# Wdu loaded in pairs of tiles, and the stores of a hypernetwork adapter held and cut in another way

### What is the reference?

```
x_sb: x [16, 512, 512]      h = cond_256 [16, 128]
dWd = ((h @ Wdd.T + bdd) * 0.1).reshape(B, BN, D)     # Wdd [BN*D, 128], 33.5 MB
dWu = ((h @ Wdu.T + bdu) * 0.1).reshape(B, D, BN)     # Wdu [D*BN, 128], 33.5 MB
down = relu(einsum('bld,bnd->bln', x, Wd + dWd) + bd)
up   = einsum('bln,bdn->bld', down, Wu + dWu) + bu
out  = x + up                                         # [16, 512, 512], 16.8 MB
```

### What does the change do?

Where the two tiles of a Wdu pair fall into adjoining ring slots, one transfer brings both, with 16 KB in a row for each partition; the three pairs that begin in the last slot stay two transfers. A transfer waits until the slots of both tiles are free, and TensorE waits for it once, ahead of the first tile. Wdu so comes in 19 transfers (13 of two tiles, 6 of one) in place of 32. The held stores wait until 27 tiles have been used, which is what the last Wdu transfer waits for too, in place of the landing of tile 30. The last chunk is stored in four transfers of 6, 6, 2 and 2 batches, where there were seven of 3, 3, 3, 3, 2, 1 and 1.

```diff
+WDU_LOADS = [load for m in range(PAIRS)
+             for load in ([(2 * m, 2)] if 2 * m % RING < RING - 1 else [(2 * m, 1), (2 * m + 1, 1)])]
+LOAD_COUNT = {t: sum(o % RING == t % RING and o <= t for o, _ in WDU_LOADS) for t, _ in WDU_LOADS}
...
-        ring = sbuf("ring", [P, RING, TILE])
+        ring = sbuf("ring", [P, RING * TILE])
...
-            def load_wdu(t):
-                if t >= RING:
-                    sp.wait_ge(wdu_used, t - RING + 1)
-                sp.dma_start(ring[:, t % RING, :], wdu[t]).then_inc(wdu_loaded[t % RING], 16)
+            def load_wdu(m):
+                for t, n in WDU_LOADS:
+                    if t // 2 == m:
+                        if t + n > RING:
+                            sp.wait_ge(wdu_used, t + n - RING)
+                        s = t % RING
+                        sp.dma_start(ring[:, s * TILE:(s + n) * TILE],
+                                     wdu[t * P * TILE:(t + n) * P * TILE].rearrange("(p n) -> p n", p=P))\
+                            .then_inc(wdu_loaded[s], 16)
...
-                    pe.wait_ge(wdu_loaded[t % RING], 16 * (t // RING + 1))
+                    if t in LOAD_COUNT:
+                        pe.wait_ge(wdu_loaded[t % RING], 16 * LOAD_COUNT[t])
...
-            act.wait_ge(wdu_loaded[(TILES - 2) % RING], 16 * ((TILES - 2) // RING + 1))
+            act.wait_ge(wdu_used, TILES - RING)
...
-            store(3, 0, 0, 3)
-            store(3, 0, 3, 3)
-            store(3, 1, 0, 3)
-            store(3, 1, 3, 3)
+            store(3, 0, 0, 6)
+            store(3, 1, 0, 6)
             store(3, 2, 0, 2)
-            store(3, 2, 2, 1)
-            store(3, 2, 3, 1)
-            act.wait_ge(out_stored, 16 * 16)
+            store(3, 2, 2, 2)
+            act.wait_ge(out_stored, 16 * 13)
```

More of the change, by code:

```diff
@@ L124, in _ @@
             load_wdu(0)
-            load_wdu(1)
             sp.wait_ge(generated, PAIRS - 2)
             load_x(1, 2, 2)
-            load_wdu(2)
-            load_wdu(3)
+            load_wdu(1)
             sp.wait_ge(generated, PAIRS - 1)
             load_x(2, 0, 2)
-            load_wdu(4)
-            load_wdu(5)
+            load_wdu(2)
             sp.wait_ge(generated, PAIRS)
             load_x(2, 2, 2)
-            for t in range(6, TILES):
-                load_wdu(t)
+            for m in range(3, PAIRS):
+                load_wdu(m)
         @block.tensor
@@ L158, in gen_wdu @@
                     t = 2 * m + h
-                    pe.wait_ge(wdu_loaded[t % RING], 16 * (t // RING + 1))
+                    if t in LOAD_COUNT:
+                        pe.wait_ge(wdu_loaded[t % RING], 16 * LOAD_COUNT[t])
                     for j in range(NQ):
+                        at = t % RING * TILE + j * BANK
                         last = nc.tensor.matmul(gen_ps[QUAD * j:QUAD * j + QUAD, h * BANK:h * BANK + BANK],
-                                                cond_t, ring[:, t % RING, j * BANK:(j + 1) * BANK], start=True, stop=True)
+                                                cond_t, ring[:, at:at + BANK], start=True, stop=True)
                     last.then_inc(wdu_used, 1)
@@ L382 @@
     wdd = Wdd.reshape(CH_TILES, PER, DCH, NQ, QUAD, COND).transpose(2, 0, 5, 3, 1, 4).reshape(TILES, COND, TILE)
-    wdu = Wdu.reshape(TILES, PER, NQ, QUAD, COND).transpose(0, 4, 2, 1, 3)
+    wdu = Wdu.reshape(TILES, PER, NQ, QUAD, COND).transpose(0, 4, 2, 1, 3).reshape(TILES, COND, TILE)
     bases = [a.reshape(NECK, DCH, P).transpose(2, 1, 0).reshape(P, DIM) for a in (Wd, bdd)]
@@ L393 @@
         "wdd": lay(wdd.reshape(PAIRS, 2, COND, TILE).transpose(0, 2, 1, 3).reshape(PAIRS, COND, 2 * TILE)),
-        "wdu": lay(wdu.reshape(TILES, COND, TILE)),
+        "wdu": np.concatenate([wdu[t:t + n].transpose(1, 0, 2).ravel() for t, n in WDU_LOADS]),
         "bases": lay(np.stack([np.concatenate(bases[0:2], axis=1), np.concatenate(bases[2:4], axis=1)]).reshape(2, P, 2, DIM)),
```

### What did one profiled run look like?

How to read it: one execution, slowest core, us unless ns; L and a number is a source line. 1 busy time by engine, 2 the same in 40 slices (tenths; PEclk the granted TensorE clock), 3 DMA queues, 4 the chain that set the end, 5 groups by cost and what they waited for, 6 DMA issues and landing times.

```text
span 244.6 us, 1861 instructions
## 1 busy us (share of the span) xinstructions
PE 189.4 (77%) x768; PEld 62.8 (26%) x768; DVE 118.3 (48%) x130; ACT 12.3 (5%) x17; POOL 0.2 (0%) x4
## 2 busy tenths in 40 slices
PE   0527455456539959969999999999858999999990
PEld 0001110111103322424343333333212333333430
DVE  0044635325430423310212133899765798989980
ACT  0000000000000002230042022000000000000000
POOL 0000000000000000000000000000000000000000
PEclk9999988656857999999999999999997999999998
DMA  7999999999999999999999999999999999999997
GB/s 254 412 444 429 429 429 429 423 426 429 426 437 429 421 429 433 425 406 447 405 429 426 417 425 419 419 424 425 423 426 429 421 427 425 418 387 422 428 419 286
DMA packets 10663, 101.84 MB, mean 416 GB/s; under 512 B 1312, under 2 KB 1312, under 8 KB 2464
## 3 DMA queue, kind: packets, MB, share of 16 engines
q1 hardware_dynamic: 7920, 83.89, 81.5%
q10 hardware_dynamic: 2736, 17.85, 17.5%
HBM read 84.95 MB, written 16.78 MB: 416 GB/s over the span
## 4 chain that ended last, share of the span: by engine, by line
PE 49%; DMA 45%; DVE 2%; issue 0%; ACTq 0%; SPq 0%
DMA x_sb<-x 22%; PE main_ps L183 18%; PE main_ps L171 17%; DMA ring<-wdu 11%; PE gen_ps L161 10%; DMA x_sb<-wdd 7%; DMA wu<-bases 6%; PE gen_ps L151 5%; DVE turned L270 2%; DVE x_sb L289 0%; DVE base L257 0%; ACTq L329 0%; SPq L115 0%
## 5 line engine op out<-in xcount | busy, mean ns | idle before, releaser
L270 DVE STREAM_TRANSPOSE turned<-gen_ps 128x1024 f32<-128x1024 f32 x32 | 40.0, 1250 | 96.6 <-PE gen_ps L161 49.2
L151 PE MATMUL gen_ps<-x_sb,small_sb 128*32 128x512 f32 x256 | 41.3, 774 | 37.2 <-DMA x_sb<-wdd 18.3
L171 PE MATMUL main_ps<-x_sb,neck 128*128 128x512 f32 x128 | 59.5, 615 | 6.3 <-DMA x_sb<-x 6.3
L183 PE MATMUL main_ps<-neck,wu 128*128 128x512 f32 x128 | 59.3, 611 | 0.0
L289 DVE SCALAR_TENSOR_TENSOR x_sb<-main_ps,small_sb,x_sb 128x512 f32<-128x512 f32 x64 | 44.5, 746 | 1.6
L161 PE MATMUL gen_ps<-ring,small_sb 128*32 128x512 f32 x256 | 31.9, 608 | 5.0 <-DMA ring<-wdu 5.0
L171 PEld LDWEIGHTS main_ps<-x_sb,neck 128*128 128x128 f32 x128 | 24.1, 195 | 42.7 <-issue 38.2
L183 PEld LDWEIGHTS main_ps<-neck,wu 128*128 128x128 f32 x128 | 23.8, 194 | 36.1 <-issue 29.4
L151 PEld LDWEIGHTS gen_ps<-x_sb,small_sb 128*32 128x32 f32 x256 | 8.5, 125 | 67.9 <-issue 34.8
L273 DVE SCALAR_TENSOR_TENSOR wu<-turned,base 128x512 f32<-128x512 f32 x16 | 16.8, 1048 | 0.5
L273 DVE SCALAR_TENSOR_TENSOR neck<-turned,base 128x512 f32<-128x512 f32 x16 | 16.7, 1041 | 0.5
## 6 DMA issues: line engine op xcount, KB each, us to landing
x_sb<-wdd SPq DMA_DIRECT2D x16, 2048.0 KB, 17.8
ring<-wdu SPq DMA_DIRECT2D x32, 1024.0 KB, 12.8
x_sb<-x SPq DMA_DIRECT2D x3, 3072.0 KB, 28.6
out<-x_sb ACTq DMA_DIRECT2D x6, 1536.0 KB, 10.7
x_sb<-x SPq DMA_DIRECT2D x2, 2048.0 KB, 28.6
x_sb<-x SPq DMA_DIRECT2D x2, 1536.0 KB, 29.4
out<-x_sb ACTq DMA_DIRECT2D x3, 1024.0 KB, 8.7
out<-x_sb ACTq DMA_DIRECT2D x4, 768.0 KB, 7.4
```

Source lines behind the costliest of these rows:

```text
L151: last = nc.tensor.matmul(gen_ps[QUAD * j:QUAD * j + QUAD, h * BANK:h * BANK + BANK], cond_t, wdd_cols(p % SLOTS, h, j), start=True, stop= ...
L171: last = nc.tensor.matmul(main_ps[b % MAIN_BANKS][:, :], neck[:, b, k * NECK:(k + 1) * NECK], x_col(k, b), start=(k == 0), stop=(k == DCH ...
L183: nc.tensor.matmul(main_ps[(BATCH + u) % MAIN_BANKS][:, :], wu[:, c % 2, b, :], neck[:, b, :], start=True, stop=True).then_inc(up_done, 1)
L270: nc.vector.transpose(turned[:, :], gen_ps[:, :]).then_inc(gen_turned, 1)
```

### How long did it take before?

| what | value |
|---|---|
| time, median of 3 runs (lowest, highest) | 247.12 us (246.56, 248.11) |
| the profiled execution: its time, its span | 246.39 us, 244.6 us |
| TensorE matmul busy | 189.4 us, 77% |
| VectorE busy | 118.3 us, 48% |
| ScalarE busy | 12.3 us, 5% |
| moved by DMA | 101.84 MB in 10663 packets, mean 416 GB/s |
| packets under 512 B, 2 KB, 8 KB | 1312, 1312, 2464 |
| chain that ended last | PE 49%, DMA 45%, DVE 2% |

### What was predicted before the run?

The prediction took the DMA engines to bound the kernel, with gains limited by the TensorE and VectorE chain. Gains of 0.6 to 1.2 us less 0 to 1 us lost made some 0.6 us gained: 246.5 us, range 244.3 to 248.8.

### What happened to the run time?

Slower: a run takes 1.1% more time than it did.

The changed kernel takes 249.96 us (median of 6 runs, 249.17 to 253.44) where the kernel before takes 247.37 us (6 runs, 246.56 to 248.86). The ratio is 1.0106, with a 95% interval of 1.0061 to 1.0151: it is slower by 1.1%. One of the six runs of the changed kernel, that of 253.44 us, was in a slower state of the chip and is left out of the ratio.

A forecast was written before the change was run, and what follows sets the result against it.

The forecast's parts named there:

- The bytes stay the same, so the longer runs can bring only the difference in rate: Wdu loads, 33.5 MB in 79 us at 426 GB/s: 16 KB runs gain an estimated 0.5 to 1%, 0.4 to 0.8 us.
- The gate as a gain of 0.4 us: At 215.6 us, where held stores are released: the new gate, opening at 207.80 us, closes a 272 GB/s hole, some 0.4 us.
- The last pair, issued beside the released stores, lands near 220 us and gives back up to 1 us: End of Wdu: one 2 MB transfer issued near 208.7 us, wanted at 219.63 us, lands close to 220 us; up to 1 us lost.
- The tail: After 238.8 us: a last 512 KB store needs about 5.5 us, to 244.3 us; sooner landing limits the gain to about 0.6 us.
- The way to the other side: Stores and last pairs share engines; TensorE waits 3 us for each of two pairs: 250 us; slower by over 1%, chance 0.17.
- The sum: Whole kernel: 0.6 to 1.2 us gained and 0 to 1 us lost, taken as a gain of some 0.6 us.

### Why was the prediction wrong?

The kernel was forecast at 246.5 us (244.3 to 248.8), most likely within 1% of before; it took 249.96 us, 1.1% more than before.

The main cause: a pair's transfer is issued only when both of its ring slots are free, so the first tile of a pair is issued one use later than before, some 4.6 us, and the load queue of this DMA-bound kernel runs empty, or nearly so, between two transfers. With that wait alone put on the old kernel, tile by tile and with all else as before, it took 251.1 us, 1.9% longer (1.5 to 2.3%). The rate from 140 to 160 us fell from 421 to 376 GB/s there and to 386 GB/s in the changed kernel. TensorE then waited 4.0 us for one pair and ran at a lower clock behind it; by 211 us, before the new gate or the last chunk could act, it was 2.2 us late.

Step by step:

- **"The bytes stay the same, so the longer runs can bring only the difference in rate" (0.4 to 0.8 us): this step failed.** It took for granted that the queue stays full, because the DMA share of the old kernel was 1.01 in the two stretches that were read. But the queue was full by only one tile of depth: a pair is used up in 5.49 us and brought in 5.0 us, so a transfer that is issued only then leaves a hole each time. The diff showed the wait; its effect on the queue was not worked out. The pure rate was better than the estimated 0.5 to 1%: 430 against 420 GB/s from 138 to 142 us, where little but Wdu moved and the queue was full, some 2%. So the term that was counted was under-sized (2% of 79 us are 1.6 us), and the one that was left out outweighed it.
- **The longer runs did something else, and more.** With the changed waits and gate kept but each pair split into two transfers of 8 KB runs, the kernel took 254.7 us, 3.1% over before, against 1.1% with 16 KB runs. While stores and loads run together, the two queues take turns packet by packet (204 and 201 packets in the changed kernel), and a packet is a row: the loads have 58% of the bytes with 16 KB rows, and 45% with 8 KB rows. The Trainium skill says in "DMA: Bandwidth & Descriptors", section "Queues, rings and completion order", that each DMA engine goes round its queues at packet granularity; the one-to-one counts here agree. The Trainium skill gives a packet there as typically about 9 to 17 descriptors; in the trace here each row is a packet, and the rows of the two queues alternate one by one.
- **The gate as a gain of 0.4 us: wrong in sign by itself, neutral in the change.** Put alone into the old kernel it cost 1.7% (251.5 us): it opens on the very use that frees the last tile's slot, the stores with their 8 to 12 KB rows took 61% of the bytes, and the last tile came 15.6 us after its issue. Four held stores of that kernel cut into rows of half the length, with the same bytes, made it 245.8 us, 0.6% faster than before. In the changed kernel, with its 16 KB loads, a gate two tiles later (219.0 us in place of 211.1) made no difference that the runs can tell (1.3% over before, against 1.1%).
- **The last pair, issued beside the released stores, lands near 220 us and gives back up to 1 us: the mechanism was right, the size too small.** The pair was issued at 211.1 us where 208.7 us was forecast, since TensorE was late by then; it took 12.4 us behind 0.7 MB that its queue still had to bring (2.82 MB moved in that time, 2.1 MB of them the pair), and TensorE waited 1.8 us.
- **The tail: right.** The last 512 KB store was given 5.5 us behind the last addition; it ended 4.7 us behind it. The end followed the last addition, as forecast, and the coarser last chunk alone changed nothing (ratio 1.0013, 0.9979 to 1.0048).
- **The way to the other side**, TensorE waiting 3 us for each of two pairs that it needs whole, 250 us, is close to what happened (4.0 and 1.8 us, and smaller waits between them), but the reason that the runs show is another: issued late, the tiles cost as much even one by one. What it costs besides that TensorE needs a pair whole was not measured by itself.
- **The sum:** 0.6 to 1.2 us gained and 0 to 1 us lost have their middle at 0.4 us, not at the 0.6 us that was forecast; beside a loss of 2.6 us this changes nothing.

What stays open: the parts don't add up, and their shares within the 1.1% are known only as far as the runs above go. That the late issue is the main part of it inside the changed kernel is argued from the run with that wait alone and from the 2.2 us lost ahead of the gate; the long rows without the late issue, which a ring of six slots might give, were not tried.

### What carries over to other kernels?

When transfers are merged over a ring, work out what each one waits for: a merged transfer waits for its last slot, and with a queue that is full by only one tile that wait alone can cost more than the merging brings. Where loads and stores share the DMA engines, the row length of a transfer can set its queue's share, as it did here, so give the loads that somebody waits for longer rows than the stores that nobody waits for, or cut the stores into shorter rows. A gate that opens on the same event that frees the last load's buffer sets the stores against that load.

### What did the runs show of the hardware?

- Two queues on the same DMA engines shared them row by row, each row a packet, and not by bytes: 204 to 201 packets and 58% to 42% of the bytes with 16 KB rows against 8 to 12 KB rows. Halving the rows of four stores (11239 packets in all, for 10663 before) raised the loads' share from 39% to 57% without a loss of rate in that stretch (421 against 427 GB/s).
- The DMA share hardly showed that the queue ran empty: it stood at 0.99 over the 20 us in which the rate fell from 421 to 386 GB/s, and at 0.7 in the two deepest holes (232 and 246 GB/s), where single rows took up to 1.6 us in place of 0.61 us. Read the GB/s beside it.
- Rows of 16 KB moved at 430 GB/s and rows of 8 KB at 420 GB/s, with one queue at work and full (138 to 142 us).
- A wait of 4.0 us was followed by a lower granted clock (0.50 from 176 to 182 us, the lower of its two levels, 1.2 GHz), and the next 24 matmuls took 2.7 us longer than the same ones elsewhere.
